# Three normalising steps of a transformer block moved from VectorE to ScalarE, with their shift made on GpSimd

**Profiler page.** One profiled execution on the slowest core, in us unless ns is written; L12 is line 12 of the kernel. 1 busy time (PEld: TensorE's weight loads), 2 busy tenths in 40 slices (PEclk: granted clock), 3 DMA queues, 4 the chain that ended last, 5 costly groups with the idle time before them and its releaser, 6 DMA issues.

```text
span 917.7 us, 17106 instructions
## 1 busy us (share of the span) xinstructions
PE 769.1 (84%) x4742; PEld 351.9 (38%) x4742; DVE 647.8 (71%) x1357; ACT 504.1 (55%) x1086; POOL 325.7 (35%) x537
## 2 busy tenths in 40 slices
PE   3669999987796999988788799998779799998775
PEld 2323333443443333344335333344344333323433
DVE  4896789655785888767487678865678678745454
ACT  4417676654343677664342567755444378766351
POOL 4401221624554112163366312153445511113366
PEclk9778999998999999999899999999899999999999
DMA  6130000010003100001000300001000200000001
GB/s 189 35 104 1 2 1 2 1 35 13 0 8 94 43 1 2 1 10 27 13 1 27 116 2 1 1 2 35 10 4 7 85 3 1 1 1 1 1 1 47
DMA packets 19723, 21.32 MB, mean 23 GB/s; under 512 B 2720, under 2 KB 17312, under 8 KB 19616
## 3 DMA queue, kind: packets, MB, share of 16 engines
q1 hardware_dynamic: 19616, 20.06, 7.2%
HBM read 11.67 MB, written 4.19 MB: 17 GB/s over the span
## 4 chain that ended last, share of the span: by engine, by line
PE 51%; issue 14%; DVE 14%; POOL 9%; ACT 8%; ACTq 0%; DVEq 0%; POOLq 0%; DMA 0%; SPq 0%
PE psF L543 13%; PE psA L499 10%; PE psF L520 8%; PE psF L609 7%; DVE pmax L870 6%; ACT probs L719 5%; PE psX L581 2%; POOL rs L1051 2%; POOL rt L1031 2%; PE psA L560 2%; PE psA L502 2%; PE psA L447 2%; POOL outb L1105 1%; DVE z L966 1%; ACT qtb L708 1%
## 5 line engine op out<-in xcount | busy, mean ns | idle before, releaser
L870 DVE TENSOR_REDUCE pmax<-psA 128x4 f32<-128x512 f32 x576 | 362.8, 686 | 95.0 <-PE psA L502 49.1
L719 ACT ACTIVATE probs<-psF 128x512 f32<-128x512 f32 (+3 forms) x768 | 324.7, 500 | 152.3 <-PE psF L520 149.8
L520 PE MATMUL psF<-qtb,kpad 128*128 128x512 bf16 (+3 forms) x768 | 232.5, 337 | 21.3 <-ACT probs L719 8.0
L499 PE MATMUL psA<-kpad,qta 128*128 128x512 bf16 x576 | 223.6, 398 | 24.2 <-DVE pmax L870 18.5
L1071 POOL TENSOR_SCALAR_AFFINE_SELECT probs<-probs 128x512 f32<-128x512 f32 x128 | 82.0, 642 | 328.5 <-ACT probs L719 328.5
L520 PEld LDWEIGHTS psF<-qtb,kpad 128*128 128x128 bf16 x768 | 74.3, 99 | 122.0 <-ACT probs L719 64.4
L543 PE MATMUL psF<-probs,vones 128*32 128x512 f32 (+3 forms) x1152 | 110.3, 493 | 3.0 <-POOL probs L1071 2.3
L499 PEld LDWEIGHTS psA<-kpad,qta 128*128 128x128 bf16 x576 | 55.3, 99 | 144.8 <-DVE pmax L870 102.6
L1029 POOL TENSOR_SCALAR ve<-mv 128x1 f32<-128x1 f32 (+1 forms) x104 | 22.1, 212 | 165.0 <-DVE mv L916 118.6
L1094 POOL TENSOR_TENSOR probs<-gt,probs 128x512 f16<-128x512 f32 x48 | 55.5, 1156 | 27.5 <-ACT probs L764 27.5
L1031 POOL TENSOR_TENSOR rt<-ve,neghalf 128x1 f32<-128x1 f32 (+1 forms) x104 | 61.3, 589 | 8.7
(11 more groups left out here) (100 smaller groups left out, 882.9 us busy)
## 6 DMA issues: line engine op xcount, KB each, us to landing
x_pre<-in_L_attn_x SPq DMA_DIRECT2D x8, 512.0 KB, 4.5
kpad<-ktall SPq DMA_DIRECT2D x64, 64.0 KB, 2.0
x_res<-in_L_attn_x SPq DMA_DIRECT2D x4, 1024.0 KB, 8.1
out<-outb SPq DMA_DIRECT2D x32, 128.0 KB, 1.7
probs<-in_L_ffn_w SPq DMA_DIRECT2D x2, 640.0 KB, 6.7
probs<-in_L_ffn_w SPq DMA_DIRECT2D x1, 704.0 KB, 9.2
wqkv<-in_L_attn_Wq SPq DMA_DIRECT2D x1, 256.0 KB, 4.6
wo<-in_L_attn_Wo SPq DMA_DIRECT2D x1, 256.0 KB, 7.7
```

Source lines behind the costliest of these rows:

```text
L499: mm = nc.tensor.matmul(psA[:, bank, :], qta[:, g % 2, qi * P:(qi + 1) * P], kpad[:, g, :, j * P:(j + 1) * P], start=True, stop=(j < qi))
L520: nc.tensor.matmul(psF[:, U % S_BANKS, 0:CH - skip], kpad[:, g, h, j * P:(j + 1) * P], qtb[:, g % 2, c * CH + skip:(c + 1) * CH], start=Tr ...
L719: nc.scalar.activation(probs[:, Q % RING, h, 0:n], psF[:, U % S_BANKS, 0:n], ACT.Exp).then_inc(exp_done, 1)
L870: nc.vector.tensor_reduce(pmax[:, qi, :, j], psA[:, max_bank(g, u, banks)[0], :].rearrange("p (h k) -> p h k", h=GH), AX.X, ALU.max).then_ ...
```

**Old kernel.**

| | us |
|---|---|
| time, median of 3 runs | 916.0 (915.17 to 918.06) |
| the profiled execution, its own time | 919.46 |
| its span in the profile | 917.7 |
| PE busy | 769.1 (84%) |
| DVE busy | 647.8 (71%) |
| ACT busy | 504.1 (55%) |
| POOL busy | 325.7 (35%) |
| chain that ended last, by engine | PE 51%, issue 14%, DVE 14%, POOL 9%, ACT 8% |

**Task.**

```python
def _layernorm(x, axis=-1, eps=1e-05):
    m = jnp.mean(x, axis=axis, keepdims=True)
    v = jnp.var(x, axis=axis, keepdims=True)
    return (x - m) / jnp.sqrt(v + eps)

# attention, per batch: softmax(q k^T, causal) * 256**-0.5 @ v, then @ Wo + bo
# feed-forward: hidden = sigmoid(x @ q(w1).T) * (x @ q(w2).T); hidden @ q(w3).T
x = x + _layernorm(_L0_attn_ref(_layernorm(x, axis=-1), ...), axis=-1)
x = x + _layernorm(_L0_ffn_ref(_layernorm(x, axis=-1), ...), axis=-1)
return x
```

**Modification.** The three steps `(x - mean) * rstd` on VectorE (residual, scaled, finish) become `x * rstd + shift` on ScalarE, with the shift `-mean * rstd` made by one more GpSimd operation per statistic. For scaled, ScalarE computes the value twice from x1: once into the f16 high half and once in f32 for GpSimd's difference; before, it copied the high half from VectorE's f32 result in the step split_x, one stage later. All these steps keep their places in the list of steps. Where VectorE waited for the reciprocal standard deviation, ScalarE waits for the shift.

```diff
--- before.py
+++ after.py
@@ -267,6 +267,7 @@
         mv1, mv2, mv3, mv4 = (sb(f"mv{i}", [P, NT, 2]) for i in range(4))
         ve1, ve2, ve3, ve4 = (sb(f"ve{i}", [P, NT]) for i in range(4))
         rt1, rt2, rt3, rt4 = (sb(f"rt{i}", [P, NT]) for i in range(4))
+        sh2, sh3, sh4 = (sb(f"sh{i}", [P, NT]) for i in range(2, 5))
 
         hT = probs[:].rearrange("p a b c -> p (a b c)").bitcast(F16)[:, 0:NC * 2 * HT * CH].rearrange(
             "p (c s h n) -> p c s h n", c=NC, s=2, h=HT)
@@ -302,6 +303,7 @@
             "y_ready", "y_bn", "y_stats", "y_var", "y_rstd", "z_ready"))
         x1_ready, x1_bn, x1_stats, x1_var, x1_rstd = (sem(n) for n in (
             "x1_ready", "x1_bn", "x1_stats", "x1_var", "x1_rstd"))
+        y_shift, x1_shift, f_shift = (sem(n) for n in ("y_shift", "x1_shift", "f_shift"))
         xs_ready, xh_ready, xl_ready, x2T_mm, x2T_ready = (sem(n) for n in (
             "xs_ready", "xh_ready", "xl_ready", "x2T_mm", "x2T_ready"))
         gate_mm, up_mm, sig_done, gate_done, hi_ready, lo_ready, y2_mm = (sem(n) for n in (
@@ -735,11 +737,26 @@
                 nc.scalar.activation(onT[:, t % 2, :], psX[:, 0:KT * P], copy,
                                      scale=float(D) ** -0.5).then_inc(onT_ready, 1)
 
-            def split_x(b, t):
-
-                act.wait_ge(xs_ready, b * NT + (t + 1))
+            def residual(b, t):
+                act.wait_ge(y_shift, b * NT + (t + 1))
+                act.wait_ge(x1_ready, FROM + b * NT + max(0, t - 1))
+                nc.scalar.activation(z[:, t % 2, :], y[:, t % 2, :], ACT.Identity, bias=sh2[:, t:t + 1],
+                                     scale=rt2[:, t:t + 1]).then_inc(z_ready, 1)
+
+            def scaled(b, t):
+
+                act.wait_ge(x1_shift, b * NT + (t + 1))
                 act.wait_ge(x2T_mm, FROM + b * NT + max(0, t - 1))
-                nc.scalar.activation(xhl[:, t % 2, 0, :], xs[:, t % 2, :], copy).then_inc(xh_ready, 1)
+                act.wait_ge(xl_ready, FROM + b * NT + max(0, t - 1))
+                for dst, signal in ((xhl[:, t % 2, 0, :], xh_ready), (xs[:, t % 2, :], xs_ready)):
+                    nc.scalar.activation(dst, x1[:, t, :], ACT.Identity, bias=sh3[:, t:t + 1],
+                                         scale=rt3[:, t:t + 1]).then_inc(signal, 1)
+
+            def finish(b, t):
+                act.wait_ge(f_shift, b * NT + (t + 1))
+                act.wait_ge(out_ready, FROM + b * NT + max(0, t - 1))
+                nc.scalar.activation(z2[:, t % 2, :], down_bank(t)[:, 0:D], ACT.Identity, bias=sh4[:, t:t + 1],
+                                     scale=rt4[:, t:t + 1]).then_inc(z2_ready, 1)
 
             def turn_x1(b, t):
                 act.wait_ge(x2T_mm, FROM + b * NT + (t + 1))
@@ -797,7 +814,8 @@
 
             def body(b, nxt):
                 run({"turn_queries": lambda b, g: queries(b, g, psX[:]), "turn_queries_max": turn_queries_max,
-                     "score": exp, "values": values, "turn_back": turn_back, "split_x": split_x, "turn_x1": turn_x1,
+                     "score": exp, "values": values, "turn_back": turn_back, "residual": residual,
+                     "scaled": scaled, "finish": finish, "turn_x1": turn_x1,
                      "gate": gate, "parts": parts, "next": {"turn_x": turn_x, "turn_keys": turn_keys,
                                                         "turn_next_max": turn_queries_max}}, b, nxt)
 
@@ -915,12 +933,6 @@
                 past_waits(dve)
                 nc.vector.bn_aggr(mv2[:, t, :], bn2[:, t, :]).then_inc(y_stats, 1)
 
-            def residual(b, t):
-                dve.wait_ge(y_rstd, b * NT + (t + 1))
-                dve.wait_ge(x1_ready, FROM + b * NT + max(0, t - 1))
-                nc.vector.tensor_scalar(z[:, t % 2, :], y[:, t % 2, :], mv2[:, t, 0:1], rt2[:, t:t + 1],
-                                        ALU.subtract, ALU.mult).then_inc(z_ready, 1)
-
             def add_x(b, t):
                 if t == 0:
                     dve.wait_ge(res_loaded, b * 16 + 16)
@@ -937,13 +949,6 @@
                 past_waits(dve)
                 nc.vector.bn_aggr(mv3[:, t, :], bn3[:, t, :]).then_inc(x1_stats, 1)
 
-            def scaled(b, t):
-
-                dve.wait_ge(x1_rstd, b * NT + (t + 1))
-                dve.wait_ge(xl_ready, FROM + b * NT + max(0, t - 1))
-                nc.vector.tensor_scalar(xs[:, t % 2, :], x1[:, t, :], mv3[:, t, 0:1], rt3[:, t:t + 1],
-                                        ALU.subtract, ALU.mult).then_inc(xs_ready, 1)
-
             def gate(b, k):
                 dve.wait_ge(up_mm, FROM + b * NK + (k + 1))
                 dve.wait_ge(sig_done, FROM + b * NK + (k + 1))
@@ -959,12 +964,6 @@
                 dve.wait_ge(f_bn, b * NT + (t + 1))
                 past_waits(dve)
                 nc.vector.bn_aggr(mv4[:, t, :], bn4[:, t, :]).then_inc(f_stats, 1)
-
-            def finish(b, t):
-                dve.wait_ge(f_rstd, b * NT + (t + 1))
-                dve.wait_ge(out_ready, FROM + b * NT + max(0, t - 1))
-                nc.vector.tensor_scalar(z2[:, t % 2, :], down_bank(t)[:, 0:D], mv4[:, t, 0:1], rt4[:, t:t + 1],
-                                        ALU.subtract, ALU.mult).then_inc(z2_ready, 1)
 
             def total(b):
 
@@ -1010,9 +1009,9 @@
 
             def body(b, nxt):
                 run({"max": max_unit, "split": split_max, "turn_out": turn_out, "normal": normal,
-                     "times_wo": times_wo, "y_spread": y_spread, "y_mean": y_mean, "residual": residual,
-                     "add_x": add_x, "x1_spread": x1_spread, "x1_mean": x1_mean, "scaled": scaled, "gate": gate,
-                     "down": down, "down_mean": down_mean, "finish": finish,
+                     "times_wo": times_wo, "y_spread": y_spread, "y_mean": y_mean,
+                     "add_x": add_x, "x1_spread": x1_spread, "x1_mean": x1_mean, "gate": gate,
+                     "down": down, "down_mean": down_mean,
                      "next": {"stats_x": stats_x, "mean_x": mean_x, "norm_x": norm_x,
                               "project": lambda n, t: project(n, t, b),
                               "rotated": rotated, "max_next": max_unit, "split_next": split_max}}, b, nxt)
@@ -1029,6 +1028,13 @@
                 nc.gpsimd.tensor_scalar(ve[:, cols], mv[:, cols, 1], eps, scale, ALU.add, ALU.mult).then_inc(var_done, 1)
                 pool.wait_ge(var_done, n)
                 nc.gpsimd.tensor_tensor(rt[:, cols], ve[:, cols], neghalf[:, cols], ALU.pow).then_inc(rstd_done, 1)
+
+            def shift(n, t, sh, rt, mv, rstd_done, shift_done):
+
+                pool.wait_ge(rstd_done, n)
+                past_waits(pool)
+                nc.gpsimd.tensor_scalar(sh[:, t:t + 1], rt[:, t:t + 1], mv[:, t, 0:1], -1.0, ALU.mult,
+                                        ALU.mult).then_inc(shift_done, 1)
 
             def mean_x(b, h):
                 pool.wait_ge(ln1_stats, FROM + b * NT + (h + 1) * CB)
@@ -1075,15 +1081,18 @@
                 pool.wait_ge(y_stats, b * NT + (t + 1))
                 past_waits(pool)
                 power(b * NT + (t + 1), slice(t, t + 1), ve2, rt2, mv2, y_var, y_rstd, EPS, 1.0)
+                shift(b * NT + (t + 1), t, sh2, rt2, mv2, y_rstd, y_shift)
 
             def x1_mean(b, t):
                 pool.wait_ge(x1_stats, b * NT + (t + 1))
                 past_waits(pool)
                 power(b * NT + (t + 1), slice(t, t + 1), ve3, rt3, mv3, x1_var, x1_rstd, EPS, XS ** -2)
+                shift(b * NT + (t + 1), t, sh3, rt3, mv3, x1_rstd, x1_shift)
 
             def split_x(b, t):
 
                 pool.wait_ge(xh_ready, b * NT + (t + 1))
+                pool.wait_ge(xs_ready, b * NT + (t + 1))
                 nc.gpsimd.tensor_tensor(xhl[:, t % 2, 1, :], xs[:, t % 2, :], xhl[:, t % 2, 0, :],
                                         ALU.subtract).then_inc(xl_ready, 1)
 
@@ -1098,6 +1107,7 @@
                 pool.wait_ge(f_stats, b * NT + (t + 1))
                 past_waits(pool)
                 power(b * NT + (t + 1), slice(t, t + 1), ve4, rt4, mv4, f_var, f_rstd, EPS * HS * HS, 1.0)
+                shift(b * NT + (t + 1), t, sh4, rt4, mv4, f_rstd, f_shift)
 
             def finish(b, t):
                 pool.wait_ge(z2_ready, FROM + b * NT + (t + 1))
```

**Outcome.** New time over old: 1.0293, so slower.

| | before | after |
|---|---|---|
| time, median | 917.03 us | 943.66 us |
| ratio, 95% interval | | 1.0293 [1.0267, 1.0318] |
| span in the profile | 917.7 us | 942.2 us |

The account below looks back on a forecast made before the run. The prediction took VectorE as mostly holding the kernel during the output projection. From 916 us it took 13 gained, added 4 lost (907), then gave 3 back for ScalarE's place between steps: 910 us, range 903 to 919.

Parts of the forecast that it names:

- longer latency in the output projection: Before the last split in the output projection, the shift's longer latency costs some 0.3 us per batch, 1 us.
- ScalarE's step: ScalarE takes about 0.42 us for each result, saving 0.14 us per rung at the end of each batch.
- the ladder that ends each batch: Batch-end chain, about 2.3 us a rung: +0.13 to +0.15 us on five rungs in four batches, 3 us lost.
- the two stretches on which the forecast rested: Third batch, output projection: VectorE busy 15.5 and 17.0 of 20 us, TensorE 15.3 and 15.6, ScalarE 10.
- The hand-over from GpSimd to itself: In each batch-end rung, the shift adds 0.20 us and a hand-over of 0.07 us.
- VectorE's relief: During the output projection VectorE loses 4.5 us of work per four tiles; counted gains are 7 and 6 us.
- the two halves in the shares of the forecast: Half gained beside the last group's scores, three batches, 7 us; a third beside the feed-forward, four batches, 6 us.
- The rival that was named: A second ScalarE wait before residual in 32 tiles reaches the chain: 921 to 927 us; chance of slower 0.21.

**Why the prediction was wrong.**

**The main cause.** The change is slower because of the shift, one GpSimd operation on 128x1 numbers: 0.27 us, and 0.21 us of GpSimd's own waiting ahead of it, 96 times. With the shift made and waited for and all three steps still on VectorE, the kernel took 940.3 us against 915.7, nearly the whole loss of 26.6 us, with TensorE's busy time and granted clock in the output projection as before (345 us, 0.93). With the shift left out, and the three steps on ScalarE as changed, it took 910.0 us against 917.1 before; with it, 943.7 us.

**The step that failed.** The prediction counted the shift as 1 us of longer latency in the output projection, and as 0.27 us less 0.14 us, saved by ScalarE's step, on twenty rungs of the ladder that ends each batch (the reciprocal deviation, the normalising step and the last addition, once per tile): 3 us, together 4 us. The runs price it at about 25 us with the steps on VectorE, and, against the same kernel without it, at about 34 us in the changed kernel. A part of that second figure is clock: in the output projection and most of the feed-forward TensorE's own busy time was 336 us without the shift and 343 us with it. Two things were wrong with it:

- In the output projection it was taken as latency alone. It is GpSimd's time in order that counts there. With the shifts made and read by nobody, the kernel took 930.5 us against 917.1, and the stretches from the last head group to the fourth down product grew from 419.9 to 433.1 us; waiting for the shifts as well left them at 433.6. In the kernel before, GpSimd was already busy for 12.45 of 20 us in the second of the two stretches on which the forecast rested; the row stood there, and only the columns of VectorE, TensorE and ScalarE were read. For ten microseconds of that stretch and its edge (679.7 to 689.9 us) the trace shows GpSimd working with gaps of 0.6 and 1.0 us only, and the split into halves, which TensorE waits for, stands behind two statistics. With the shifts made and read by nobody, TensorE's wait for the split rose from 15.2 to 33.4 us. In the changed kernel it was 17.6 us: there much of the price shows elsewhere, in TensorE's waits for ScalarE.
- At the ends a rung grew from 2.3 to 2.8 us, by all of 0.48 us. The hand-over from GpSimd to itself was taken to be 0.07 us, as between its two operations for the reciprocal deviation, and was 0.21 us. And ScalarE saved nothing: its step on the down product took 0.563 us against VectorE's 0.542. With the steps on VectorE, waiting for the shift cost 10 us over the four ends.

**ScalarE's step.** It was put at 0.42 us, after the plain copy of the same 128x256 elements. With scale and bias read from memory it took 0.60 us, 0.18 us more (0.563 us on the down product). The Trainium skill says the same in "ScalarE: Activation LUTs", What ACT_TABLE_LOAD costs: 186 ns + 0.833 N with immediates, and about 93 ns for each pointer operand; as an estimate from that page, 399 and 585 ns for 256 elements. The trace agrees within 20 ns, with 419 and 601 ns. By that page the saving of 0.14 us a rung would have been gone from the sum. This error cost little: without the shift the kernel took 910.0 us at the same 0.60 us.

**The gain.** VectorE's relief was put at 13 us in the output projection. Without the shift the same stretches fell from 419.9 to 407.6 us, 12.3 us, which looks like the forecast but doesn't confirm it: 9 us of it are TensorE's own busy time, 336 us at a granted clock of 0.96 against 345 us at 0.93, and TensorE's idle time, which the relief was to shorten, fell by some 3 us. What share of the higher clock came with the closer work isn't known. With the shift there, moving the steps from VectorE to ScalarE gained less still: 433.6 us with the shift made and waited for on VectorE, 429.9 us in the changed kernel. So the agreement of 12.3 with 13 is in part luck, and so is that of 910.0 us with the forecast of 910, whose sum held 4 us for the shift. That the gain came in the two halves in the shares of the forecast was not tested.

**The rival that was named.** The strongest way to the slower side was ScalarE's waits holding back the exponentials, 921 to 927 us (its sum, 916 + 8 + 4, is 928). The mechanism is there as a part and was not the main cause. TensorE's waits for the exponentials rose from 8.0 to 20.5 us and those for ScalarE's copies in the output projection from 1.4 to 10.1 us; without the shift they were 16.2 and 4.8 us, in a kernel no slower than the one before. So ScalarE's place in order cost little by itself; behind the late shift it cost more. How much of the time that is was not isolated. One piece was: at the batch boundary ScalarE finishes the last tile and only then loads its table (1.28 us) for the next batch, where it had loaded it under the ladder before. With the last tile's finish of each batch on VectorE, the kernel took 939.1 us rather than 943.7, though the intervals of the two ratios overlap narrowly, and the trace puts 4.2 us of that at the batch ends.

**By parts.** Residual and scaled on ScalarE alone took 930.1 us against 915.7, all of the loss in the output projection and the feed-forward, and finish alone 933.9 us, all of it at the batch ends. They make 14 and 18 us, together more than the whole, so neither part of the change is sound as written. The whole change lost 26 us by the traces' stages, in this way: the shift made and waited for added 13.7 us in the output projection and feed-forward and 9.7 us at the ends, and then the move from VectorE to ScalarE took 3.7 us off the first and added 6.2 us at the ends, 4.2 of them at the boundary.

What was not tried: a shift made in less time on GpSimd (without the extra semaphore step ahead of it), or on another engine.

**What to carry to other kernels.**

When a change hands work to a third engine, read that engine's row in the very stretch, for its place in order as well as its busy time: an engine busy for 35% of the span may have no gap where the work lands. Price a tiny operation by its whole turn (wait for the operand, operation, hand-over to the next), and count how often that turn lies in a serial ladder; here 0.48 us on 96 statistics outweighed 44 us of work taken off VectorE. When a run comes out at the time that was forecast, look at the granted clock and at busy and idle time apart before calling the reason confirmed. To tell an operation's latency from the time that it takes, run it once with a reader that waits and once with none.

**What the hardware showed that was not expected.**

- GpSimd's operation on 128x1 that depends on its own previous result started 0.07 us after it in one place (ve to rt, a plain wait) and 0.21 us after it in another (rt to shift, a wait with a semaphore increment behind it). The increment is the difference in the code; it was not tested by itself.
- The shift with one factor read from memory took 0.265 us (median, in the changed kernel), ve with immediates 0.192 us.
- A ScalarE activation of 128x256 took 0.60 us with scale and bias from memory and 0.42 us with neither; on the down product in PSUM, with both from memory, it took 0.563 us.
